# A message-passing layer on one core: the row search spread over four slots, POOL's subtraction behind three slots of gathers, statistics moved ahead of a product

## What was changed

The nine steps of the search, done before slot 0 until now, are done as step 0 before slot 0 and two more in each of slots 0 to 3, on PE, DVE and ACT. The work behind the search (`windows_dve`, `windows_sp`) comes after slot 3, and the flag after slot 4. The splitting of the edge attributes into three bf16 parts (`PIECE_ACT`, `PIECE_DVE`, `PIECE_SP`) begins one to two slots later. POOL gathers three slots ahead (`AHEAD`) instead of seven, so that its first subtraction, in slot 6, stands behind the gathers of slots 0 to 8 instead of 0 to 12; the eight buffers stay. In every slot DVE does the statistics of a node tile ahead of the product of c0 and c1 instead of behind it.

```diff
+AHEAD = 3
 def pool_slot(...):
-            if q + XB - 1 < NQ:
-                pool_gather(pool, q + XB - 1)
+            if q + AHEAD < NQ:
+                pool_gather(pool, q + AHEAD)
 def pe_slot(...):
+            if q < len(SEARCH):
+                rows_pe(pe, SEARCH[q][0:1])
...
                 pe_coef(pe, q0, s + 1, (2,))
+                if q < len(SEARCH):
+                    rows_pe(pe, SEARCH[q][1:2])
                 pe_coef(pe, q0, s + 1, (0, 1))
...
-        PIECE_ACT = {0: ((high_act, 1),), 1: ((middle_act, 1),), 2: ((high_act, 2), (middle_act, 2)),
-                     3: ((high_act, 3),), 4: ((middle_act, 3), (high_act, 4)), 5: ((middle_act, 4),)}
-        PIECE_DVE = {1: ((rest_dve, 1),), 2: ((low_dve, 1), (rest_dve, 2)), 3: ((low_dve, 2),), 4: ((rest_dve, 3),),
-                     5: ((low_dve, 3), (rest_dve, 4)), 6: ((low_dve, 4),)}
+        PIECE_ACT = {2: ((high_act, 1),), 3: ((middle_act, 1), (high_act, 2)), 4: ((middle_act, 2), (high_act, 3)),
+                     5: ((middle_act, 3), (high_act, 4)), 6: ((middle_act, 4),)}
+        PIECE_DVE = {3: ((rest_dve, 1),), 4: ((low_dve, 1), (rest_dve, 2)), 5: ((low_dve, 2), (rest_dve, 3)),
+                     6: ((low_dve, 3), (rest_dve, 4)), 7: ((low_dve, 4),)}
+        PIECE_SP = {4: 1, 5: 2, 6: 3, 7: 4}
+        SEARCH = ((1, 2), (3, 4), (5, 6), (7, 8))
 def dve_slot(...):
-            if edge:
-                product(0, 2)
             if stats:
...
                 ln_stats(y[:, y1, :, :], p % 2, range(OT)).then_inc(s_st, 1)
+            if edge:
+                product(0, 2)
+            if q < len(SEARCH):
+                count_dve(dve, SEARCH[q][0:1])
             if stats:
                 ln_parts(dve, p % 2, p)
             if edge:
                 product(3, 2)
+            if q < len(SEARCH):
+                count_dve(dve, [i for i in SEARCH[q][1:2] if i < NP])
 def act_slot(...):
+            if q < len(SEARCH):
+                count_act(act, SEARCH[q][0:1])
...
+            if q < len(SEARCH):
+                count_act(act, SEARCH[q][1:2])
 def _(sp):
             pad_sp(sp)
+            straight(sp, sp_slot, False, 0, SHARED)
             windows_sp(sp)
-            straight(sp, sp_slot, False, 0, SHARED)
 def _(pool):
-            for q in range(1, XB - 1):
+            for q in range(1, AHEAD):
                 pool_gather(pool, q)
 def _(act):
-            count_act(act, range(0, NP - 1))
             act_transposed(act, 0, 0)
-            count_act(act, range(NP - 1, NP + 1))
+            count_act(act, (0,))
 def _(dve):
-            count_dve(dve, range(0, NP))
+            count_dve(dve, (0,))
+            straight(dve, dve_slot, False, 0, 1)
             sorted_dve(dve)
+            straight(dve, dve_slot, False, 1, SHARED)
             windows_dve(dve)
-            straight(dve, dve_slot, False, 0, 1)
+            straight(dve, dve_slot, False, SHARED, SHARED + 1)
             flag_dve(dve)
-            straight(dve, dve_slot, False, 1, SHARED)
 def _(pe):
-            rows_pe(pe, range(0, NP - 1))
             pe.wait_ge(s_cst, 16)
             pe_transpose(pe, 0, 0)
-            rows_pe(pe, range(NP - 1, NP + 1))
+            rows_pe(pe, (0,))
```

More of the change, by code:

```diff
@@ L830, in sp_slot @@
                 harmonics_in(sp, q + 3)
-            if q in (2, 3, 5, 6):
-                harmonics_sp(sp, (2, 3, 5, 6).index(q) + 1)
+            if q in PIECE_SP:
+                harmonics_sp(sp, PIECE_SP[q])
         SHARED = LAG - 3
@@ L838, in straight, with run @@
                 slot(eng, q - q % WINS, q % WINS, q - q % WINS, nodes)
-        def run(eng, slot, nodes):
-            straight(eng, slot, nodes, SHARED, NQ + (LAG + 3 if nodes else 2))
+        def run(eng, slot, nodes, first=SHARED + 1):
+            straight(eng, slot, nodes, first, NQ + (LAG + 3 if nodes else 2))
         NT = E_PAD // P
@@ L980, in _ @@
             pad_sp(sp)
+            straight(sp, sp_slot, False, 0, SHARED)
             windows_sp(sp)
-            straight(sp, sp_slot, False, 0, SHARED)
             def fast():
-                run(sp, sp_slot, True)
+                run(sp, sp_slot, True, SHARED)
                 for i in range(WINS):
@@ L990, in slow @@
             def slow():
-                run(sp, sp_slot, False)
+                run(sp, sp_slot, False, SHARED)
                 general_sp(sp)
@@ L999, in _ @@
             tables_pool(pool)
-            for q in range(1, XB - 1):
+            for q in range(1, AHEAD):
                 pool_gather(pool, q)
-            straight(pool, pool_slot, False, 0, SHARED)
+            straight(pool, pool_slot, False, 0, SHARED + 1)
             def slow():
@@ L1013, in _ @@
             middle_act(act, 0)
-            count_act(act, range(0, NP - 1))
             act_transposed(act, 0, 0)
-            count_act(act, range(NP - 1, NP + 1))
-            straight(act, act_slot, False, 0, SHARED)
+            count_act(act, (0,))
+            straight(act, act_slot, False, 0, SHARED + 1)
             def slow():
@@ L1040, in _ @@
         def _(pe):
-            rows_pe(pe, range(0, NP - 1))
             pe.wait_ge(s_cst, 16)
             pe_transpose(pe, 0, 0)
-            rows_pe(pe, range(NP - 1, NP + 1))
+            rows_pe(pe, (0,))
             pe.wait_ge(s_wsc, 1)
-            straight(pe, pe_slot, False, 0, 1)
+            straight(pe, pe_slot, False, 0, SHARED)
             flag_pe(pe)
-            straight(pe, pe_slot, False, 1, SHARED)
+            straight(pe, pe_slot, False, SHARED, SHARED + 1)
             def slow():
```

## What the kernel has to compute

```python
summand = _tensor_product(x[src], edge_attr_9, [w0, w1, w2, w3, w4])
agg = jax.ops.segment_sum(summand, dst, num_segments=100000) / sqrt(10)
out = layernorm(x + agg)          # over 128 features, eps 1e-5
```

## Where the time went without the edit

| | before |
|---|---|
| time, median of 3 runs (lowest to highest) | 731.35 us (729.2 to 734.6) |
| the profiled execution's own time | 730.76 us |
| its span | 729.0 us |
| busy: PE, DVE, ACT, POOL | 614.8 (84%), 638.5 (88%), 568.3 (78%), 429.5 us (59%) |
| moved by DMA | 216.81 MB, mean 297 GB/s |
| chain that ended last | DVE 26%, SP's queue 23%, issue 19%, DMA 15%, POOL 7%, PE 6% |

### Its profile

How to read it: one execution, slowest core, us unless ns; L and a number is a source line. 1 busy time by engine, 2 the same in 40 slices (tenths; PEclk the granted TensorE clock), 3 DMA queues, 4 the chain that set the end, 5 groups by cost and what they waited for, 6 DMA issues and landing times.

```text
span 729.0 us, 20787 instructions
## 1 busy us (share of the span) xinstructions
PE 614.8 (84%) x5922; PEld 283.3 (39%) x6016; DVE 638.5 (88%) x1925; ACT 568.3 (78%) x1411; POOL 429.5 (59%) x502
## 2 busy tenths in 40 slices
PE   2877699999998898899889898889889998899662
PEld 0223344444444443344344444444334443444331
DVE  4586599999999999899999999899989998999663
ACT  1444188888888888788888888888888887888766
POOL 7777876565676666666666666576656765500000
PEclk9999799999999999999999999999999999999855
DMA  6248899999999999999999999999999999999983
GB/s 197 74 118 250 271 260 327 327 336 327 324 329 330 317 322 322 310 332 330 313 337 341 321 337 321 340 309 333 328 315 329 347 318 318 327 312 288 290 251 119
DMA packets 175153, 216.81 MB, mean 297 GB/s; under 512 B 25039, under 2 KB 129396, under 8 KB 175031
## 3 DMA queue, kind: packets, MB, share of 16 engines
q10 hardware_dynamic: 42785, 129.03, 49.1%
q1 hardware_dynamic: 119702, 60.65, 31.6%
q0 software_dynamic: 12544, 25.72, 12.5%
HBM read 134.82 MB, written 80.41 MB: 295 GB/s over the span
## 4 chain that ended last, share of the span: by engine, by line
DVE 26%; SPq 23%; issue 19%; DMA 15%; POOL 7%; PE 6%; ACT 2%; ACTq 0%; POOLq 0%; another core or an unknown queue 0%; DVEq 0%
SPq L825 20%; DVE prod L687 10%; DMA win<-msg_scratch 8%; DVE st L615 8%; POOL xg L500 7%; DMA msg_scratch<-mrow 5%; SPq L814 3%; DVE ha_y L697 2%; PE c_ps L541 2%; ACT search_on L655 1%; PE mt_ps L588 1%; DVE rstd L640 1%; PE mt_ps L591 1%; DVE nmr L645 1%; DVE both L623 1%
## 5 line engine op out<-in xcount | busy, mean ns | idle before, releaser
L500 POOL DMA_INDIRECT xg<-x,src_tab x392 | 405.5, 1034 | 130.8 <-issue 127.3
L655 ACT ACTIVATE search_on<-ha_y,nmr,rstd 128x128 f32<-128x128 f32 x784 | 322.2, 482 | 59.8 <-DVE nmr L645 58.5
L687 DVE TENSOR_TENSOR prod<-xts,c_ps 128x1024 f32<-128x1024 f32 (+1 forms) x294 | 299.4, 1024 | 3.5 <-PE c_ps L541 3.0
L541 PE MATMUL c_ps<-ht,gsel_sb 128*128 128x512 bf16 x396 | 120.2, 385 | 66.9 <-DVE prod L687 63.6
L615 DVE BATCH_NORM_STATS2 st<-ha_y 128x6 f32<-128x128 f32 x784 | 160.7, 279 | 0.0
L557 PEld LDWEIGHTS agg_ps<-win,mask 64*64 64x64 f32 x3136 | 89.5, 138 | 79.5 <-issue 79.5
L572 PE MATMUL agg_ps<-xn,cst_sb 128*128 128x512 f32 x196 | 107.2, 630 | 12.8 <-ACT ha_y L759 12.8
L557 PE MATMUL agg_ps<-win,mask 64*64 64x128 f32 x3136 | 114.2, 285 | 0.0
L514 POOL TENSOR_TENSOR dloc<-win,node_base 128x8 f32<-128x8 f32 x98 | 20.6, 210 | 148.6 <-DMA win<-msg_scratch 146.1
L588 PE MATMUL mt_ps<-prod,w_sb 128*32 128x512 f32 x784 | 105.3, 609 | 2.4 <-DVE prod L687 2.4
L729 DVE TENSOR_TENSOR mask<-iota_f,dloc 128x512 f32<-128x512 f32 x98 | 67.4, 688 | 42.6 <-POOL dloc L514 22.1
(11 more groups left out here) (70 smaller groups left out, 310.0 us busy)
## 6 DMA issues: line engine op xcount, KB each, us to landing
win<-msg_scratch SPq DMA_DIRECT2D x784, 64.5 KB
xn<-nodes_in ACTq DMA_DIRECT2D x98, 512.0 KB
out<-search_on ACTq DMA_DIRECT2D x98, 512.0 KB
msg_scratch<-mrow ACTq DMA_DIRECT2D x98, 258.0 KB
xg<-x,src_tab POOLq DMA_INDIRECT x392
ht<-harm_scratch SPq DMA_DIRECT2D x48, 60.0 KB
harm_scratch<-hp SPq DMA_DIRECT2D x6, 250.0 KB
harm_scratch<-hp SPq DMA_DIRECT2D x6, 200.0 KB
```

The lines of the kernel that those rows point to most:

```text
L500: pool.indirect_dma_start(out=xg[:, b, t, :], out_offset=None, in_=x[:, :], in_offset=bass.IndirectOffsetOnAxis(ap=src_tab[:, c:c + 1], ax ...
L541: last = nc.tensor.matmul(pair[:, i, :], gsel_sb[:, c * P:(c + 1) * P], ht[:, s % WINS * QE:(s % WINS + 1) * QE], start=True, stop=True)
L655: last = nc.scalar.activation(ot[:, j, :], yt[:, j, :], ACT.Identity, bias=nmr[:, sl, j:j + 1], scale=rstd[:, sl, j:j + 1])
L687: v.tensor_tensor(prod[:, h, c:c + n, :], xts[:, h, :].unsqueeze(1).to_broadcast([P, n, QE]), pair[:, 0:n, :], ALU.mult).then_inc(s_prod, 1)
```

## A guess before measuring

It took POOL's gather queue to bound the first 100 us, then VectorE and the DMA engines together. Sum: 731.35 - 15 (first mask) - 2 (statistics) + 1 (gathers) = 715 us, 704 to 728 in eight of ten cases.

## Timing with the edit

Slower: a run takes 0.54% more time than it did.

The changed kernel takes 734.92 us (median of 20 runs, 729.49 to 740.0) against 730.63 us (20 runs) for the kernel before: ratio 1.0054, 95% interval 1.0028 to 1.0079. The change gains nothing and costs about half a per cent.

A forecast was written before the change was run, and what follows sets the result against it.

The forecast's parts named there:

- by VectorE and the DMA engines together: After the first 100 us, bound by VectorE, busy 188 of 200 us, and the DMA engines, share 1.01.
- The head start of 15 us: Start of the kernel: earlier subtraction and spread search bring the first mask near 64 us instead of 78.75, 15 us gained.
- The statistics: Every slot: a product covers a dependent step of 0.1 us; 10 us at most over 98, about 2 left.
- The other side: With three slots of lead PE waits for xg, 0.3 us in 98 slots: 745 us; slower by over 1% given 0.12.
- The 1 us put on gathers no longer made ahead: Gathers on POOL: those no longer made ahead were to cost about 1 us.

## Looking back

### Why the prediction was wrong

Forecast: 715 us, faster by 2%. Measured: 734.92 against 730.63 us, a ratio of 1.0054.

**The main cause.** SyncE's stream of window loads sets the pace, not VectorE. SyncE issues eight window loads a slot, one after the other, and in every two slots a load of coefficients and a read of offsets. Two slots take 13.1 us on average, where VectorE left undisturbed would need 2 x 6.28 = 12.6 before and 12.2 after the change, and SyncE has no slack to give: it waits about 8 us in 500 for others. Its 784 window loads take 648.6 us from first to last in the kernel before and 648.7 us in the changed one. What the change saves on VectorE and POOL turns into waits for windows: ahead of the masks VectorE waits 29.5 us in 500 instead of 20.1. The proof is the pair with four loads of twice the rows in place of eight, the same bytes: the kernel before falls to 701.44 us, its slot to VectorE's own 6.29 us, and there the change brings 18.9 us (682.51 us).

**The step that failed** is the sentence that the kernel is bound first by POOL's gathers and then "by VectorE and the DMA engines together". The rows behind it, VectorE busy 188 of 200 us and a DMA share of 1.01, are busy shares. The chain of waits on the page had SyncE's queue at 23%, 20 points of it on the line of the window loads. It entered neither the sum nor the rivals; what the runs showed in its place is SyncE's 13.1 us for two slots, and that half as many loads take 32 us off the kernel before.

**The head start of 15 us.** It was right in kind: the first product starts 11.9 us earlier and the first mask 10.2 us earlier (68.58 instead of 78.75; the forecast was 64). It was wrong as a term of the sum, since the windows do not come faster: SyncE's first window load starts at 58.9 us in the profiled changed kernel and at 57.5 us before, because it now waits for the flag behind slot 4 (4.0 us, its last wait before that load). By the tenth tile the head start has become 1.4 us of delay. Where it goes is seen in two rows of the changed kernel's timeline, in the slot that starts after the mask at 84.31 us:

```profile
94.40 0.20 POOL L515 TENSOR_TENSOR dloc<-win,node_base 128x8 f32<-128x8 f32 x1 [4.59 <-DMA win<-msg_scratch]
...
94.70 1.46 PE L542 MATMUL c_ps<-ht,gsel_sb 128*128 128x512 bf16 x3 [4.77 <-DMA ht<-harm_scratch]
```

POOL waits 4.59 us for windows and PE 4.77 us for coefficients, and both come from SyncE's queue, the coefficients behind the window loads of the slot. The shorter lead of the gathers alone says the same of the end: the first mask at 68.92 us without its wait of 9.63 us, and a time of 729.9 us, ratio 1.0004 (0.9965 to 1.0042). There 5.9 us of the head start were still there at tile 10 and 1.8 at tile 90, so the steady stretch took most of it back.

**The statistics.** The forecast put at most 0.1 us on a slot and let full DMA engines take most of it. The order is worth 0.20 us in an undisturbed slot (6.28 to 6.08), so the size was half of what it is. What was left of it at the end is nothing that these runs resolve (with the new order alone 731.04 us in ten runs, ratio 0.9988, 0.9942 to 1.0035); the 2 us of the forecast lie within that interval. That little would be left was right, but not for the reason given, full DMA engines: with 51 MB less to move the changed kernel still took 719.2 us, and with four loads a slot the same engines moved 348 GB/s and the change was worth 18.9 us.

**The other side.** The feared way to 745 us, gathers that come late with three slots of lead, did not occur: in the profiled changed kernel PE waited for a gather once, 15.5 us ahead of its first transposition. The 1 us put on gathers no longer made ahead is too small for these runs to show.

**Left open.** The half per cent on the slow side. Neither the gathers' lead nor the statistics alone costs anything that these runs resolve, which leaves the spread search with the moved flag and attribute stores, or the parts together; that was not run alone. The traces point that way. In the changed kernel four groups of attribute stores stand between SyncE's first 32 window loads, two in the kernel before, and the next window load comes at 96.44 us, against 87.36 before and 88.17 with the shorter lead of the gathers alone. PE's waits for coefficients from 50 to 150 us, none in the kernel before, are in the changed kernel and with the shorter lead alone:

```profile
PE c_ps L542 <- DMA ht<-harm_scratch: 10.2, 4, 4.8
```

```profile
PE c_ps L542 <- DMA ht<-harm_scratch: 2.0, 1, 2.0
```

So the ramp eats the head start in the changed kernel, which shows where it goes but not the half per cent. The spans of the profiled pair differ by 1.5 us, the medians by 4.3, and the starts of the window loads by 1.4, but in the changed kernel with lighter or fewer transfers those loads start at 55.7 and 55.1 us, so that start is no firm cost of the change. It is also not shown what holds SyncE's issues up beyond 0.33 us, to as much as 1.97 us. The hold-ups matter: they are 81 us in 500 in the kernel before, and an estimate without them is 13.1 - 81 x 13.1 / 500 = 11.0 us for two slots, under VectorE's 12.6. So SyncE is the limit with its hold-ups, not by its instructions alone; fewer bytes did not lessen them (293.1 us for 610 loads, against 283.6 for 608), and halving the number of loads shortens both its own time and theirs.

### What to carry to other kernels

Before a wait is counted as a gain, ask which engine never waits: here the queue that issued the transfers had 8 us of waits in 500, and what was saved elsewhere came back as waits for its loads. A busy share of 94% on an engine and a DMA share of 1.0 do not make either the limit; a queue's instructions are left out of the busy shares, so its own timeline and waits have to be read. Here the way on is fewer transfers to issue, or a second engine that issues some; only the first was tried, and only for its time, with windows that do not hold the right rows.

### What the runs showed of the hardware

A load of 128 rows of 516 bytes cost SyncE, which issued it, 0.33 us at the median, and 16 of them with their address arithmetic and hold-ups took 10.6 to 11.3 us in the stretches shown, 0.7 us each. The Trainium skill, page "DMA: Bandwidth & Descriptors", section "Issuing engines are not separate DMA queues", says that issuing from several engines saves only the issuing time, which is usually small relative to the DMA itself. In this case the issuing time, hold-ups included, was the limit of the kernel: with half as many loads for the same bytes 733 us became 701 us. Issuing from several engines was not run here.

The DMA share of the profile stayed at 0.99 to 1.06 while the rate was 247, 325 and 348 GB/s in different kernels. It is the time that packets were under way, and a share of 1.01 at 325 GB/s here was no sign of full engines: 348 GB/s went through them with fewer loads.
